# Odd cores: two column blocks of V by Strassen products, and Wo's first block loaded in quarters

### Which function is being tuned?

```python
def attn(X, Wq, bq, Wk, bk, Wv, bv, Wo, bo):     # 16 heads of 128, causal
    Q = (X @ Wq.T + bq).reshape(B, S, H, d_head) * scale
    K = (X @ Wk.T + bk).reshape(B, S, H, d_head) * scale
    V = (X @ Wv.T + bv).reshape(B, S, H, d_head)
    scores = einsum('bqhd,bkhd->bhqk', Q, K)      # masked with -inf above the diagonal
    attn = softmax(scores)
    out = einsum('bhqk,bkhd->bqhd', attn, V).reshape(B, S, D)
    return out @ Wo.T + bo

def ffn(x):                                       # 5632 hidden, int weights minus 128, times a scale
    return qlinear(silu(qlinear(x, gate)) * qlinear(x, up), down)

x = x + attn(layernorm(x))                        # x is (4, 2048, 2048) float32
x = x + ffn(layernorm(x))
```

### What does the change do?

On odd cores V's blocks 1 and 2 are no longer made one tile after the other. Two tiles of 128 rows and two halves of 256 columns, with the 2048 summands split in two, make a 2x2 by 2x2 product of blocks, which is done in seven products of 8 matmuls each (128 rows, 256 columns) in place of eight. They go in four units `("s", b, u)`: three of two products and one of one. GpSimd makes the five sums of h1's blocks for each pair of tiles, VectorE the five sums of Wv's blocks once per column block (two of them in place), and VectorE adds the products up from PSUM into V, where ScalarE had copied each V tile. Pairs stand between K and Q units (`mixed`), and the shares of V over the heads are changed.

On all cores the first column block of Wo is loaded in four parts at set slots of heads 12 to 15 (before: in two halves); the first parts of the product with Wo rotate over three PSUM banks (before: two). On even cores the second block's first half is loaded after head 9, and the first rows of gate weights later.

```diff
@@ Role 1 (odd cores)
-         vshare=[4, 4, 4, 4, 3, 3, 3, 3, 4, 4, 4, 4, 4, 8, 8],
+         vshare=[4, 8, 8, 12, 4, 8, 8, 12, 4, 4, 4, 4, 4, 6, 6],
-         wv_at={(h, "end"): [(b, q) for q in range(4)] for h, b in ((-1, 1), (3, 2), (8, 3))}, weigh=True,
-         dmask=list(range(9))),
+         wv_at={(h, "end"): [(b, q) for q in range(4)] for h, b in ((-1, 1), (3, 2), (7, 3))}, weigh=True,
+         dmask=list(range(9)), vpairs=[1, 2]),
@@ units
+    def mixed(self, fs, vs):
+        if not vs or vs[0][0] != "s" or len(vs) == 4:
+            return fs + vs
+        out = fs[:-len(vs) // 2]
+        fs = fs[len(out):]
+        for i in range(0, len(vs), 4):
+            out += fs[:1] + vs[i:i + 2] + fs[1:2] + vs[i + 2:i + 4]
+            fs = fs[2:]
+        return out
@@ GpSimd
+        def pool_combine(g, r, m, n):
+            _, b, u = r.pairs[n]
+            i = u // 2
+            a11, a12, a21, a22 = (h_block(r, m, t, k) for t in (i, i + 1) for k in range(2))
...
+            for x, (p, q, op, unit) in enumerate(((a11, a12, ALU.add, 0), (a21, a22, ALU.add, 1), (a11, a22, ALU.add, 2),
+                                                  (a21, a11, ALU.subtract, 2), (a12, a22, ALU.subtract, 3))):
+                if n:
+                    _, b0, u0 = r.pairs[n - 1]
+                    g.wait_ge(pj_mm, r.pj[("s", b0, u0 + unit)] + 1)
+                out = m.hc[x].rearrange("p (c t) -> p c t", c=8, t=128)
+                g.tensor_tensor(out, p, q, op).then_inc(hc_cb, 1)
@@ GpSimd's share
-                if h == H - 3:
-                    load_wo(g, m, 0, (1,))
+                combine_pairs(g, r, m, h, "k")
...
-                if h == 12:
-
-                    if not r.first:
-                        g.wait_ge(pj_mm, r.pj[("v", 3, r.nt - 1)] + 1)
-                    g.wait_ge(av_mm, r.avn[(11, len(r.groups) - 1)] + 1)
-                    load_wo(g, m, 0, (0,))
-
+                if h == 12 and not r.first:
+                    g.wait_ge(pj_mm, r.pj[("v", 3, r.nt - 1)] + 1)
+                    load_first_wo(g, m, 0)
+                    g.wait_ge(s_mm, r.ns * 13 + 2)
+                    load_first_wo(g, m, 1)
+            if r.first:
+                g.wait_ge(av_mm, r.avn[(11, len(r.groups) - 1)] + 1)
+                for p, slot in enumerate((4, 6, 9, 11)):
+                    g.wait_ge(s_mm, r.ns * 13 + slot)
+                    load_first_wo(g, m, p)
+            else:
+                g.wait_ge(wql, 16 * H)
+                load_first_wo(g, m, 2)
+                g.wait_ge(s_mm, r.ns * 14 + 2)
+                load_first_wo(g, m, 3)
...
-            load_wo(g, m, 1)
+            load_wo(g, m, 1, (0, 1) if r.first else (1,))
@@ VectorE
+        def dve_v_unit(v, r, m, f):
...
+            v.wait_ge(pj_mm, r.pj[f] + 1)
+            if u % 4 == 0:
+                if n:
+                    v.wait_ge(vm_ad, done)
+                v.tensor_scalar_mul(r2, half(0, 0), 1.0).then_inc(vm_ad, 1)
+                v.wait_ge(vm_ad, done + 1)
+                v.tensor_tensor(v_out(m, b, i, 1), r2, half(0, 1), ALU.add).then_inc(vm_ad, 1)
+                v.tensor_scalar_mul(r1, half(0, 1), -1.0).then_inc(vm_ad, 1)
...
+            else:
+                v.wait_ge(vm_ad, done + 8)
+                v.tensor_tensor(v_out(m, b, i, 0), r1, half(3, 0), ALU.add).then_inc(vm_ad, 1)
@@ TensorE
+        def pe_v_piece(t, r, m, f, piece):
...
+            if piece == 0:
+                wait_copied(t, r, r.units[n - 3])
+                t.wait_ge(vw_sm, 5 * (b - 1) + (2, 4, 5, 5)[unit])
+                t.wait_ge(hc_cb, 5 * r.pair_of(f) + (1, 2, 4, 5)[unit])
...
+            total = 8 * len(products)
+            for q in range(total * piece // r.cut, total * (piece + 1) // r.cut):
+                lhs, rhs = products[q // 8]
+                c = q % 8
+                out = bank(proj_bank(r, n))[:, q // 8 * 256:(q // 8 + 1) * 256]
+                mm = t.matmul(out, lhs[:, c, :], rhs[:, c, :], start=(c == 0), stop=(c == 7))
@@ TensorE, Wo parts in the last head
-                if i < 2:
-                    t.wait_ge(pj_ev, r.npj)
+                if i < 3:
+                    t.wait_ge(pj_ev, r.npa)
                 else:
-                    t.wait_ge(o_ev, i - 1)
+                    t.wait_ge(o_ev, i - 2)
```

More of the change, by code:

```diff
@@ L54 @@
     dmask: list
+    vpairs: list
     def __post_init__(self):
@@ L101, in __post_init__ @@
         self.npj = len(self.pj)
+        self.units = sorted(self.pj, key=self.pj.get)
+        self.npa = sum(f[0] != "s" for f in self.units)
+        self.pairs = [f for f in self.units if f[0] == "s" and f[2] % 4 == 0]
         self.oseq = []
@@ L110, in __post_init__, with copied, pair_of, v_end @@
         self.oseq += [(3, tt, 0) for tt in range(self.no)]
+    def copied(self, f):
+        return sum(x[0] != "s" for x in self.units[:self.pj[f] + 1])
+    def pair_of(self, f):
+        return self.pairs.index((f[0], f[1], f[2] // 4 * 4))
+    def v_end(self, b):
+        return ("s", b, 2 * self.nt - 1) if b in self.vpairs else ("v", b, self.nt - 1)
+    def pairs_in(self, h):
+        if not 0 <= h < 4 * len(self.vpairs):
+            return []
+        first = sum(self.vshare[:h]) // 4
+        return list(range(first, first + self.vshare[h] // 4))
+    def combined(self, h, place):
+        here = self.pairs_in(h)
+        if place == "end":
+            return self.pairs_in(h + 1)[:1]
+        return here[1:2] * (len(here) > 2) if place == "start" else here[2 if len(here) > 2 else 1:]
     def width(self, j):
@@ L131, in q_of @@
         last = (max(tiles) * 128 + 127) // self.qw
-        return max(self.pj[("q", h, p)] for p in range(first, last + 1))
+        return [("q", h, p) for p in range(first, last + 1)]
     def on_bank(self, k, i):
@@ L152, in v_of @@
     def v_of(self, h):
-        return ("w", h // 2 % 2, self.nt - 1) if self.halves and h >= 12 else ("v", h // 4, self.nt - 1)
+        return ("w", h // 2 % 2, self.nt - 1) if self.halves and h >= 12 else self.v_end(h // 4)
     def masked(self, k):
@@ L175, in fill_b @@
         out = [[[], []] for _ in range(self.nslot + 3)]
-        vs = [("v", b, i) for b in range(1, 3 if self.halves else 4) for i in range(self.nt)]
+        vs = []
+        for b in range(1, 3 if self.halves else 4):
+            if b in self.vpairs:
+                vs += [("s", b, i) for i in range(2 * self.nt)]
+            else:
+                vs += [("v", b, i) for i in range(self.nt)]
         if self.halves:
@@ L182, in fill_b @@
                 n = self.vshare[h]
-                fs, vs = fs + vs[:n], vs[n:]
+                fs, vs = self.mixed(fs, vs[:n]), vs[n:]
                 npos = 2 * self.ns
@@ L221, in unit_cost @@
             return 0.216 * OH / self.cut
+        if f[0] == "s":
+            return 0.109 * (8 if f[2] % 4 == 3 else 16) / self.cut
         return {"k": 0.216, "q": 0.189, "v": 0.216, "w": 0.109}[f[0]] * NCH / self.cut
@@ L320 @@
     xs: list
+    hc: list
+    vw: list
+    vr: list
 ARENA = 210944
@@ L388, in build_nc @@
         av_mm, av_ev = sem("av_mm"), sem("av_ev")
+        vw_sm, hc_cb, vm_ad = (sem(n) for n in ("wv_summed", "tiles_combined", "vm_added"))
         ln_dm = [sem(f"ln_turned{i}") for i in range(2)]
@@ L439, in build_nc @@
             pb=[b16(a, 4096) for a in (188928, 193024, 40960)], bo=b16(197120, 4096),
-            wo=[[b16(a, 8192), b16(a + 8192, 8192)] for a in (155136, 73728, 93696, 171520)],
+            wo=[[b16(a, 8192), b16(b, 8192)]
+                for a, b in ((155136, 163328), (202752, 81920), (93696, 101888), (171520, 179712))],
             ws=[Weights(raw=b16(202752, 8192), s1=b16(114688, 2048), s52=b16(110592, 4096),
@@ L450, in build_nc @@
             sd=[f32(101376 + i * 2048, 2048) for i in range(2)],
-            xs=[f32(105472 + i * 2048, 2048) for i in range(7)])
+            xs=[f32(105472 + i * 2048, 2048) for i in range(7)], hc=[], vw=[], vr=[])
         last = Maps(
@@ L457, in build_nc @@
             kb=[b16(98304 + i * 4096, 4096) for i in range(2)], qb=[b16(106496 + i * 1792, 1792) for i in range(2)],
-            pb=[b16(a, 4096) for a in (110080, 114176, 204288)],
+            pb=[b16(a, 4096) for a in (110080, 114176, 206848)],
             at=b16(118272, 28672), xt=[f32(a, 8192) for a in (118272, 126464, 134656, 171520)],
@@ L474, in build_nc @@
             sd=[f32(78848 + i * 2048, 2048) for i in range(2)],
-            xs=[f32(82944 + i * 2048, 2048) for i in range(7)])
+            xs=[f32(82944 + i * 2048, 2048) for i in range(7)],
+            hc=[b16(130816 + i * 2048, 2048) for i in range(5)],
+            vw=[b16(a, 4096) for a in (141056, 197120, 201728)], vr=[f32(a, 1024) for a in (145152, 205824)])
         def neg_max(k, i):
@@ L640, in next_wv @@
                 if q == 0:
-                    g.wait_ge(pj_mm, r.pj[("v", b - 1, r.nt - 1)] + 1)
+                    g.wait_ge(pj_mm, r.pj[r.v_end(b - 1)] + 1)
                 load_wv(g, m, b, q)
```

(147 more changed lines are left out.)

3 lines of the change are left out of this document (2 added, 1 removed).

### What does the profiler show before the change?

The page is one execution under the profiler, slowest core; times in us unless marked ns, Lnnn a source line. Parts: engine busy times, 40 slices in busy tenths (PEclk is TensorE's granted clock), DMA queues, the critical chain, the costliest instruction groups (busy, mean ns, idle before and its releaser), DMA issues.

```text
span 1601.5 us, 27892 instructions; the slowest of 8 cores (1581.9 to 1601.5 us)
## 1 busy us (share of the span) xinstructions
PE 1555.7 (97%) x10054; PEld 929.9 (58%) x10054; DVE 850.5 (53%) x1556; ACT 523.5 (33%) x827; POOL 127.7 (8%) x178
## 2 busy tenths in 40 slices
PE   4999999999989899999999999999999999999998
PEld 2555565555555345577777777777777544444443
DVE  5454353444535357577777777777777423212111
ACT  2444354454543103245453535444444100000000
POOL 0010010000000730000000000000000100000000
PEclk9999999999999899999999999999999999999999
DMA  9397596596688726444444444444443797747210
GB/s 230 91 156 144 96 151 123 90 153 104 123 147 117 177 57 211 96 86 66 80 76 76 79 80 80 80 80 80 80 75 68 150 213 154 153 87 175 53 54 32
DMA packets 136446, 177.15 MB, mean 111 GB/s; under 512 B 102000, under 2 KB 102000, under 8 KB 130288
## 3 DMA queue, kind: packets, MB, share of 16 engines
q0 software_dynamic: 24992, 112.73, 39.8%
q1 hardware_dynamic: 111312, 62.55, 17.3%
HBM read 236.06 MB, written 18.87 MB: 159 GB/s over the span
## 4 chain that ended last, share of the span: by engine, by line
PE 93%; DMA 3%; DVE 2%; issue 1%; ACT 0%; DVEq 0%; SPq 0%; ACTq 0%
PE PS L1478 36%; PE PS L1309 22%; PE PS L1537 21%; PE PS L1408 6%; PE PS L1382 2%; PE PS L1354 2%; DMA AR<-AR 2%; PE PS L1441 2%; DMA AR<-x 1%; PE PS L1252 1%; PE PS L1328 1%; DVE AR L829 0%; ACT AR L1132 0%; DVEq L1629 0%; DVE AR L879 0%
## 5 line engine op out<-in xcount | busy, mean ns | idle before, releaser
L1478 PE MATMUL PS<-AR 128*128 128x384 bf16 (+1 forms) x4704 | 576.6, 286 | 0.7 <-DVE AR L1096 0.3
L1478 PEld LDWEIGHTS PS<-AR 128*128 128x128 bf16 x4704 | 424.1, 98 | 153.3 <-issue 1.2
L1309 PE MATMUL PS<-AR 128*128 128x384 bf16 (+1 forms) x2112 | 390.9, 342 | 2.5 <-ACT AR L1132 2.2
L1537 PE MATMUL PS<-AR 128*128 128x512 bf16 x1584 | 342.0, 379 | 0.0
L1309 PEld LDWEIGHTS PS<-AR 128*128 128x128 bf16 x2112 | 204.7, 98 | 163.6 <-issue 7.5
L1537 PEld LDWEIGHTS PS<-AR 128*128 128x128 bf16 x1584 | 155.0, 98 | 186.6
L1215 ACT ACTIVATE AR<-AR,SM 128x2048 bf16<-128x2048 bf16 x82 | 160.0, 2011 | 0.0
L1158 ACT ACTIVATE AR<-PS,SM 128x1152 bf16<-128x1152 f32 (+2 forms) x144 | 112.8, 791 | 143.7 <-DVE SM L844 127.5
L1043 DVE TENSOR_TENSOR PS<-PS,AR 128x512 f32<-128x512 f32 x36 | 25.2, 699 | 239.5 <-PE PS L1537 239.4
L844 DVE TENSOR_REDUCE SM<-PS 128x1 f32<-128x1152 f32 (+2 forms) x144 | 109.5, 816 | 73.9 <-PE PS L1358 73.9
L1220 ACT ACTIVATE AR<-PS 128x384 f32<-128x384 f32 x84 | 38.9, 489 | 319.1 <-DVE AR L929 192.9
(11 more groups left out here) (78 smaller groups left out, 1065.7 us busy)
## 6 DMA issues: line engine op xcount, KB each, us to landing
AR<-wgp POOLq DMA_DIRECT2D x44, 512.0 KB, 6.8
AR<-wup POOLq DMA_DIRECT2D x44, 512.0 KB, 6.5
AR<-wdp POOLq DMA_DIRECT2D x8, 1664.0 KB, 32.3
AR<-x SPq DMA_DIRECT2D x9, 1024.0 KB, 16.4
AR<-x POOLq DMA_DIRECT2D x9, 1024.0 KB, 7.8
x<-AR SPq DMA_DIRECT2D x9, 1024.0 KB, 4.7
AR<-x SPq DMA_DIRECT2D x36, 256.0 KB, 5.3
y<-AR SPq DMA_DIRECT2D x36, 256.0 KB, 3.5
```

Source lines behind the costliest of these rows:

```text
L1309: mm = t.matmul(out, lhs, rhs, start=(c == 0), stop=(c == NCH - 1))
L1478: mm = t.matmul(out, w[:, c * 128:(c + 1) * 128], h[:, c, ca:cb], start=(c == 0), stop=(c == 7))
L1537: mm = t.matmul(ring(j), m.a[k][:, tt * 128:(tt + 1) * 128], m.wd[dm % 2][p][:, (k - k0) * 512:(k - k0 + 1) * 512], start=(k == 0), stop=( ...
```

### How fast was the old version?

| what | value |
|---|---|
| time, median of 3 runs | 1604.77 us |
| time of the profiled execution | 1603.05 us |
| span of its slowest core (core 2) | 1601.5 us |
| spans of the 8 cores | 1581.9 to 1601.5 us |
| spans of the odd cores 1, 3, 5, 7 | 1596.2, 1598.2, 1596.6, 1600.4 us |
| TensorE busy (core 2) | 1555.7 us, 97% |
| VectorE busy (core 2) | 850.5 us, 53% |
| ScalarE busy (core 2) | 523.5 us, 33% |
| GpSimd busy (core 2) | 127.7 us, 8% |
| TensorE's share of the chain that ended last | 93% |

### What was expected?

TensorE was taken to bound the longest core: on odd cores 13 us saved less 4 us for late maxima gains 9, core 7 about 1591 us; with 2 to 3 us for timed runs, 1593 us, range 1585 to 1603 us.

### Did it help?

The kernel now needs 7.5% more time.

The changed kernel takes 1724.64 us (median of 4 runs, 1721.77 to 1729.47) against 1604.08 us for the kernel before in the same comparison: 1.0754 times as long, 95% interval 1.073 to 1.0778. In the profiled execution (1721.77 us) all the loss is on the odd cores.

The account below looks back on a forecast made before the run.

Parts of the forecast that it names:

- 2 to 3 us added for a timed run over its longest span: Whole kernel: timed runs were taken to exceed the longest core's span by 2 to 3 us, giving 1593 us.
- GpSimd's sums of h1's blocks: Odd cores, V pairs: estimated 2 us per sum, 10 us per pair, and expected to keep ahead.
- 4 us for late maxima: Odd cores: charge for row maxima delayed in VectorE's queue, leaving a gain of 9 us.
- The saving of 13 us in TensorE's work: Odd cores, V pairs: TensorE's time per pair falls from 7.2 to 6.4 us; 16 pairs save 13 us.
- The additions in VectorE's queue: Odd cores: 11 operations per pair at 0.4 us, 4.4 us per pair, 70 us in all, mostly hidden.
- 1588 us for it from the Wo part: Even core 2: third bank and smaller, earlier Wo loads remove half or more of its 20 us behind core 0.
- both halves were needed: Core 2 at 1601.5 us would hide a gain on odd cores alone, with core 7 at 1600.4 us.
- The named way to a slower end: Odd cores: one maximum per pair held 1.5 us, TensorE's clock falls; 24 us lost, about 1615 us; chance of slower 0.14.

### Why was the prediction wrong?

Forecast were 1593 us, a range of 1585 to 1603 us and a gain; measured were 1724.64 us and a loss of 7.5%. The main cause: GpSimd's 80 sums of h1's blocks, made in bursts, hold up VectorE's scaling of the exponentials, and through it the row maxima and TensorE; with the sums taken out of the change, 106 of the 121 us are gone. (The 2 to 3 us added for a timed run over its longest span were 1.5 to 1.9 us in every execution with both numbers; that did not matter.)

- **Main cause, and the step that failed.** The prediction had GpSimd's sums of h1's blocks at an estimated 2 us each, "should keep ahead" of the products, and charged 4 us for late maxima: it treated GpSimd's work as free so long as it was done in time, and what that work does to VectorE's other operations was put at nothing. The speed was right (2.15 us each), and the sums did keep ahead: TensorE waited for none of them. But VectorE's bf16 scaling of the exponentials did not run beside them: on core 1 each of the 16 scalings that started during a sum was held until that sum was over, and twelve until the end of a burst, 6.5 to 10.2 us for an operation of 0.7 us. The next row maximum stood behind it, and TensorE could not write the next scores. With 80 such sums that nobody reads added to the kernel before, in bursts of five, it took 1720.32 us, against 1602.77 us for the kernel before in that comparison. With the sums taken out of the change it took 1618.45 us. With the same 80 sums started one or two at a time just behind a scaling, the kernel before took 1602.72 us against 1602.4 us. With the sums made by VectorE itself, which took 53 us of its time, the changed kernel took 1646.15 us, 78 us less than with GpSimd.
- **Where the 124 us of core 1, the slowest, are.** Its span went from 1596.2 to 1720.2 us. TensorE's idle time ahead of the score matmuls rose by 65 us (6.2 to 70.9), ahead of the V pairs' products by 28.5 us, and ahead of the product with V by 8.5 us: 102 us in sum. The other 22 us are longer busy time, 1558.1 to 1580.1 us, although fewer columns go through TensorE.
- **The saving of 13 us in TensorE's work** was forecast from 0.226 and 0.114 us for a matmul of 512 and 256 columns. In the changed kernel the 896 products took 116.4 us, 0.130 us each, about what the 512 replaced matmuls had cost (512 x 0.226 = 116 us): nothing was saved. Between the stalls the granted clock fell; on core 1 it was 0.90 of full speed from 100 to 620 us, where it had been 1.00. The engine had stood idle for a fifth of that stretch. With the sums left out, and the clock there at 0.99, the 896 products took 105.2 us, so some 10.6 us are saved when TensorE is kept busy. The 0.90 is a mean of stretches at two levels, as these three of core 1 show (length; busy us and count of TensorE, its weight loads, VectorE, ScalarE and GpSimd; granted clock; DMA share; GB/s):

```profile
285.00:290.00 5.00, 0.60 (x4) 0.32 (x4) 4.59 (x7) 0.11 (x1) 0.33 (x1) 0.91 0.34 66
290.00:295.00 5.00, 2.80 (x10) 1.46 (x11) 1.75 (x4) 3.11 (x4) 0.00 (x0) 0.50 0.13 27
305.00:325.00 20.00, 19.52 (x130) 12.26 (x127) 14.39 (x21) 6.71 (x9) 12.71 (x7) 1.00 0.46 89
```

  TensorE was busy for 0.60 us of the first five, and then its clock was 0.50. The Trainium skill ("TensorE: Matmul & The Clock Gate", section "Part 1: The HAM clock gate") puts the array's lower level at 1.2 GHz, half of 2.4 GHz, and the 0.50 agrees.
- **The additions in VectorE's queue** were forecast at 0.4 us each and 70 us in all: they took 0.41 to 0.42 us from PSUM. The one with both inputs in SBUF took 0.73 us on average, against 0.42 us with GpSimd's sums left out, as it too met them. With the sums left out the kernel was still 20 us longer than with V as before (1618.45 against 1598.31 us); cutting the additions from 11 to 4 for a pair took off 5 us, so the 4 us charged for late maxima were too little even without GpSimd's sums. What makes up the rest was not isolated: in the trace of the kernel without the sums TensorE's scores wait 14.0 us in place of 6.6, its products 7.2 us for Wv's sums, and the product with V 8.6 us for a transposing DMA. The new shares of V over the heads, which leave some heads with less work between the slots, were not tested alone.
- **The even cores.** The prediction took core 2, at 1601.5 us in one execution, for as near the end as the odd cores, and forecast 1588 us for it from the Wo part. Core 2 is at 1589.4 us with the change and at 1584.5 us with the Wo part alone. But in 23 other executions of the kernel before core 2 took 1582.2 to 1597.8 us, and an even core ended last in one of them. So the premise that both halves were needed came from an unusual execution, and that core 2 came near the forecast is in good part luck: the kernel before gives such values without the change. What the runs do show: TensorE's wait for the addition behind a Wo part, 8.2 and 6.7 us on two of the four even cores before, is on none of them with the Wo part alone. The longest even core then took 1583.2 to 1590.0 us in nine executions, against 1583.5 to 1606.7 us before, and the kernel 1598.31 us, 0.996 of before (0.9936 to 0.9984).
- **The named way to a slower end**, VectorE's additions with GpSimd busy beside them, had the right engines but the wrong culprit and size: it held up one maximum for each pair by 1.5 us, 24 us in all. Seven of the eleven additions for a pair were worth 5 us, while on core 1 the scalings became 94 us longer (172.3 against 78.3 us). A hold can last for what is left of GpSimd's burst, 9.00 us in one case for a scaling that takes 0.55 us alone. The profile before had a hint of it: on core 7 the 16 scalings of 1280 columns took 921 ns on average, against 553 ns in a stretch (130 to 330 us) where GpSimd made no additions, and nearly all of that excess is one scaling. The timeline of core 7 before, in the last head, shows the collision (start us, length us, engine, line; L683 is GpSimd's addition of the bias bo, L856 the scaling):

```profile
768.08 6.97 POOL L683 TENSOR_TENSOR AR<-AR 128x3584 f32<-128x3584 f32 x1 [10.49 <-DVE AR L869]
...
768.97 6.43 DVE L856 TENSOR_SCALAR AR<-AR,SM 128x1280 bf16<-128x1280 bf16 x1
```

  The scaling takes 6.43 us and ends at 775.40 us, 0.35 us behind GpSimd's addition.

### What carries over to other kernels?

Elementwise work given to GpSimd is not free because GpSimd is idle: look at what VectorE runs in the same stretch, and at whether a short bf16 operation from SBUF to SBUF, as the scaling here, lies on the critical chain there. If it does, start GpSimd's work one or two operations at a time from the end of that operation, into the time in which VectorE reads PSUM; the same 80 sums, some 168 us of GpSimd's time, that cost 118 us in bursts of five then cost nothing that could be measured (0.9997 of the kernel before, 0.9974 to 1.002). In the profile the sign is one group whose mean has grown while its median has not, and a longest one that ends together with a burst of the other engine.

### What did the runs show of the hardware that was not expected?

- A hold can last through several of GpSimd's instructions. On core 1 after, in a burst of five sums (10.43 us from 274.89 us on), a scaling that started in the first sum took 9.00 us and ended behind the fifth. In another stretch four sums took 8.78 us from 160.33 us on, and there VectorE got in between. These are lines of that timeline (L763 is GpSimd's sum, L1007 an addition of VectorE with both inputs in SBUF, L957 the scaling):

```profile
160.33 8.78 POOL L763 TENSOR_TENSOR AR<-AR 128x1024 bf16<-128x1024 bf16 x4 [5.48 <-PE PS L1456]
...
162.51 2.29 DVE L1007 TENSOR_TENSOR AR<-AR 128x256 f32<-128x256 f32 x1
...
165.31 1.82 DVE L957 TENSOR_SCALAR AR<-AR,SM 128x1280 bf16<-128x1280 bf16 x1
```

  Each waited for the end of one sum only, and took 2.29 and 1.82 us. GpSimd's queue shows no gap there either: in the trace each of the four sums starts before the one in front has ended, as in the burst. Why VectorE got in here and not there is open.

- Operations of VectorE with an input in PSUM were not held: 0.41 to 0.42 us for 256 columns and 211.8 us for the 112 maxima, with the sums and without. Those with both inputs in SBUF were: the ten sums of Wv's blocks took 1.53 us on average with GpSimd's sums and 1.22 us without.
- A bf16 sum of 128x1024 took 2.15 us on GpSimd and 0.68 us on VectorE, 3.1 times as long.
